# First attention of a gated cross-attention stack: a batch's token-major scores in one step, and VectorE's order

## The diff under test

TensorE makes a batch's token-major scores in all four row quarters at once, into banks 2, 3, 0 and 1; banks 2 and 3 also hold two quarters of the turned scores. It does so between the two parts of `attend`, which is split. The scores wait for the first exponentials of the batch two before, and the turned scores for the first maxima of the next batch. VectorE takes both maxima and the negation ahead of the addition of the output and the normalisation; `ln_apply` goes to the start of a group's first batch, `ln_stats` to the end of the group before, and the wait for the load of x ahead of the loop.

```diff
-    SC, ST, MISC, PV = (0, 1), (2, 3, 4, 5), 6, 7
+    SC, ST, MISC, PV = (2, 3, 0, 1), (2, 3, 4, 5), 6, 7
...
-        def scores(g, b, hf):
-            n = 2 * (g.n * T + b) + hf
+        def scores(g, b):
+            m = g.n * T + b
             pe.wait_ge(s["qT"], g.n + 1)
-            pe.wait_ge(s["KM"], g.n * T + b + 1)
-            wait(pe, s["max"], n)
-            for r in range(2):
-                p0 = (2 * hf + r) * ROWS
+            pe.wait_ge(s["KM"], m + 1)
+            wait(pe, s["max"], 2 * m)
+            wait(pe, s["exp"], 2 * m - 3)
+            for r in range(a.GROUPS):
+                p0 = r * ROWS
                 last = pe.matmul(k.bank(a.SC[r])[:, 0:HPR * S], a.qT[g.u][p0:p0 + ROWS, b * P:(b + 1) * P],
                                  a.KM[g.u][p0:p0 + ROWS, b, :, :], start=True, stop=True)
-            last.then_inc(s["scores"], 1)
+            last.then_inc(s["scores"], 2)
...
             wait(pe, s["exp"], 2 * m)
+            pe.wait_ge(s["max"], min(2 * m + 3, 2 * T * count))
...
+
+        def attend_sums(g, b):
+            m = g.n * T + b
             for j in range(HPR):
                 for r in range(a.GROUPS):
                     last = pe.matmul(k.bank(a.PV)[r * ROWS:(r + 1) * ROWS, P:2 * P], a.ones[:, j, :],
...
                 scores_turned(g, b)
-                if more2:
-                    scores(*a.slot(g, b + 2), 0)
...
                 if m > 0:
                     attend(*a.slot(g, b - 1))
                 if more2:
-                    scores(*a.slot(g, b + 2), 1)
+                    scores(*a.slot(g, b + 2))
+                if m > 0:
+                    attend_sums(*a.slot(g, b - 1))
...
-            src = k.psum[:, a.SC[0]:a.SC[0] + 2, 0:HPR * S].rearrange("p r (j s) -> p r j s", j=HPR)
-            dve.wait_ge(s["scores"], n + 1)
+            bank = a.SC[2 * hf]
+            src = k.psum[:, bank:bank + 2, 0:HPR * S].rearrange("p r (j s) -> p r j s", j=HPR)
+            dve.wait_ge(s["scores"], n + 2 - hf)
...
             for b in range(T):
+                if b == 0 and k.two_ahead(g):
+                    k.ln_apply(dve, g.next().next(), g.n + 2, a.xn)
                 if b + 2 < T or has_next:
                     maxima(*a.slot(g, b + 2), 0)
-                if b == 0 and k.two_ahead(g):
-                    if not has_prev:
-                        dve.wait_ge(k.s_x, 16 * k.X_LOADS)
-                    k.ln_stats(dve, g.next().next(), g.n + 2)
-                elif b == 1 and k.two_ahead(g):
-                    k.ln_apply(dve, g.next().next(), g.n + 2, a.xn)
+                    maxima(*a.slot(g, b + 2), 1)
+                    negate(*a.slot(g, b + 2))
+                if b == 1 and has_next:
+                    values(g.next())
                 if has_prev or b > 0:
                     dve.wait_ge(s["pv"], g.n * T + b)
                     if has_prev or b > 1:
                         add_output(*a.slot(g, b - 2))
                     normalise(*a.slot(g, b - 1))
-                if b + 2 < T or has_next:
-                    maxima(*a.slot(g, b + 2), 1)
-                    negate(*a.slot(g, b + 2))
-                if b == 1 and has_next:
-                    values(g.next())
+                if b == 3 and g.n + 3 < g.count:
+                    k.ln_stats(dve, Group(g.n + 3, g.count, g.base), g.n + 3)
...
+        dve.wait_ge(k.s_x, 16 * k.X_LOADS)
+        k.ln_stats(dve, first.next().next(), 2)
```

More of the change, by code:

```diff
@@ L498, in pe @@
         for b in range(2):
-            for hf in range(2):
-                scores(first, b, hf)
+            scores(first, b)
         pe.wait_ge(s["qT"], 2)
@@ L505, in pe @@
         attend(last, T - 1)
+        attend_sums(last, T - 1)
         output(last, T - 1)
```

## What the kernel has to compute

```python
qh = (q @ Wq.T + bq).reshape(B, Nq, H, D).transpose(0, 2, 1, 3)     # q = layernorm(x)
kh = (k @ Wk.T + bk).reshape(B, Nkv, H, D).transpose(0, 2, 1, 3)    # k = v = ctx
vh = (v @ Wv.T + bv).reshape(B, Nkv, H, D).transpose(0, 2, 1, 3)
attn = softmax(einsum('bhqd,bhkd->bhqk', qh, kh) * D ** -0.5, axis=-1)
out = einsum('bhqk,bhkd->bhqd', attn, vh).transpose(0, 2, 1, 3).reshape(B, Nq, C)
x = x + tanh(g_xattn[0]) * (out @ Wo.T + bo)
```

## Baseline

| | |
|---|---|
| time, median of 3 runs | 1994.8 us (1993.88 to 1996.05) |
| profiled execution: time, span of the slowest core | 1991.69 us, 1989.9 us |
| first and last start of L407, 64 batches | 24.1 and 410.8 us |
| 200 to 300 us: TensorE matmuls, VectorE, ScalarE, GpSimd busy | 96.52, 73.58, 57.55, 20.54 us |
| granted TensorE clock, 200 to 300 us | 1.00 |
| L407, four matmuls of two row quarters, at 204.20 us | 0.79 us |
| L616 VectorE, one group's values (four instructions), at 222.39 us | 0.88 us |
| L229 VectorE, a group's last three aggregates, at 212.61 us | 0.28 us |
| L243 VectorE, layer norm applied to one group (four instructions), at 217.25 us | 2.49 us |
| L243, mean of one instruction over the whole kernel | 450 ns |

### One profiled run, no edit

How to read it: one execution, slowest core, us unless ns; L and a number is a source line. 1 busy time by engine, 2 the same in 40 slices (tenths; PEclk the granted TensorE clock), 3 DMA queues, 4 the chain that set the end, 5 groups by cost and what they waited for, 6 DMA issues and landing times.

```text
span 1989.9 us, 48540 instructions; the slowest of 8 cores (1976.7 to 1989.9 us)
## 1 busy us (share of the span) xinstructions
PE 1861.5 (94%) x19766; PEld 1447.7 (73%) x19766; DVE 1307.6 (66%) x3588; ACT 1110.2 (56%) x1660; POOL 631.0 (32%) x650
## 2 busy tenths in 40 slices
PE   6999999969999999699999999999999697879999
PEld 3666666648888888577777777777777545667798
DVE  3677777655666664576677677777776487856653
ACT  2555555534444443477777777777777483424421
POOL 3222222104454554422333333333332203734300
PEclk9999999979999999899999999999999897989899
DMA  7000000015554443000000000000000000021000
GB/s 209 10 9 12 9 9 9 3 37 119 105 109 89 87 98 74 10 8 5 5 5 5 5 5 5 5 5 5 5 2 1 22 0 26 2 107 63 2 7 6
DMA packets 33028, 64.58 MB, mean 32 GB/s; under 512 B 5465, under 2 KB 10184, under 8 KB 32296
## 3 DMA queue, kind: packets, MB, share of 16 engines
q1 hardware_dynamic: 31712, 61.11, 12.7%
q10 hardware_dynamic: 1096, 0.37, 0.1%
HBM read 60.39 MB, written 1.08 MB: 31 GB/s over the span
## 4 chain that ended last, share of the span: by engine, by line
PE 65%; DVE 6%; issue 3%; ACT 2%; POOL 2%; DMA 1%; DVEq 0%; SPq 0%; POOLq 0%; ACTq 0%
PE psum L1100 7%; PE psum L1599 6%; PE psum L1551 5%; PE psum L1553 4%; PE psum L1552 4%; PE psum L1078 3%; PE psum L1080 3%; PE psum L1565 3%; PE psum L1079 3%; PE psum L1580 3%; PE psum L1625 3%; PE psum L2424 3%; PE psum L1589 3%; PE psum L2178 3%; PE psum L1632 3%
## 5 line engine op out<-in xcount | busy, mean ns | idle before, releaser
L1856 POOL TENSOR_TENSOR sb_arena<-sb_arena 128x1024 f32<-128x1024 f32 x64 | 122.0, 1906 | 440.8 <-DVE sb_arena L1940 440.8
L1183 POOL TENSOR_TENSOR sb_arena<-sb_arena 128x512 f32<-128x512 f32 x128 | 165.2, 1300 | 175.1 <-DVE sb_arena L1297 121.2
L1928 DVE TENSOR_REDUCE sb_arena<-sb_arena 77x16 f32<-77x1024 f32 (+1 forms) x128 | 154.2, 1205 | 70.0 <-ACT sb_arena L1717 49.7
L1297 DVE TENSOR_TENSOR sb_arena<-sb_arena,psum 128x512 f32<-128x512 f32 x144 | 97.5, 685 | 142.4 <-PE psum L1080 91.0
L1551 PE MATMUL psum<-sb_rounded 128*77 128x512 f32 (+1 forms) x384 | 182.3, 475 | 3.9 <-DVE sb_rounded L1921 3.9
L540 ACT ACTIVATE sb_arena<-psum 77x1024 f32<-77x1024 f32 x128 | 131.0, 1024 | 92.4 <-PE psum L427 92.4
L1156 ACT ACTIVATE sb_arena<-psum 128x512 f32<-128x512 f32 x144 | 86.1, 598 | 167.7 <-PE psum L1080 164.5
L1100 PEld LDWEIGHTS psum<-sb_f_down,sb_arena 128*128 128x128 f32 x1152 | 150.0, 192 | 16.9 <-POOL sb_arena L1183 6.2
L1100 PE MATMUL psum<-sb_f_down,sb_arena 128*128 128x128 f32 x1152 | 152.9, 276 | 2.7 <-POOL sb_arena L1183 2.6
L235 POOL TENSOR_TENSOR sb_ln_ve<-sb_ln_mom,sb_eps 128x4 f32<-128x4 f32 x72 | 20.3, 282 | 421.7 <-DVE sb_ln_mom L229 421.6
L1552 PE MATMUL psum<-sb_rounded 128*77 128x512 f32 (+1 forms) x384 | 151.9, 396 | 0.0
(11 more groups left out here) (318 smaller groups left out, 4483.5 us busy)
## 6 DMA issues: line engine op xcount, KB each, us to landing
sb_arena<-f_spread SPq DMA_DIRECT2D x32, 1024.0 KB
sb_arena<-in_ctx_T_dram SPq DMA_DIRECT2D x16, 154.0 KB, 2.2
sb_arena<-in_ctx_tok_dram SPq DMA_DIRECT2D x16, 154.0 KB
sb_x<-in_x_dram SPq DMA_DIRECT2D x2, 1216.0 KB, 18.0
sb_x_wide<-f_spread SPq DMA_DIRECT2D x4, 512.0 KB, 5.8
sb_arena<-f_spread SPq DMA_DIRECT2D x4, 512.0 KB, 7.5
sb_x_wide<-in_f_w_dram SPq DMA_DIRECT2D x1, 2048.0 KB, 12.4
sb_x<-in_f_w_dram SPq DMA_DIRECT2D x4, 512.0 KB, 6.4
```

Of the source, the lines that this page charges most:

```text
L1183: pool.tensor_tensor(f.h[c % f.ring], f.prod[c % 2], f.spread[g.u][:, c, :], ALU.mult).then_inc(s["h"], 1)
L1856: pool.tensor_tensor(q, q, f.inv[1].unsqueeze(2).broadcast_to([P, HEADS, f.hd]), ALU.mult).then_inc(s["qn"], 1)
L1928: dve.tensor_reduce(f.ss[j][0:n], f.sq[j][0:n].rearrange("p (h d) -> p h d", h=HEADS), AX, ALU.add).then_inc(s["ss" + e], 1)
```

## Expected

TensorE bounded the stage before; a 5.85 us loop through VectorE would bound it after. Groups gaining 0.6 us and losing 3.2 us lose about 39 us over 15 groups: 2032 us, 8 times in 10 between 1992 and 2052 us.

## Timing with the edit

Slower: a run takes 2.3% more time than it did.

The changed kernel takes about 2040 us against 1995.3 us (median of 5 runs) before. The ratio is 1.023, 95% interval 1.0213 to 1.0247: about 45 us slower. Three of its five runs had a die at a lowered clock and are left out; the other two are 2041.0 and 2039.7 us.

What follows compares the result with a forecast made beforehand.

Steps and rivals of the forecast that it cites:

- A pair of scores falls away on TensorE once a batch: TensorE, first attention: four quarters side by side save a pair's 0.79 us; TensorE alone would need about 5.2 us a batch.
- A loop through VectorE of 5.85 us closes, so that the pair gives almost nothing: Output, scores, maxima, negation, addition, normalisation, next output: 5.85 us a batch against about 6.0 before, a gain of 0.15 us.
- The values' 0.88 us stand inside the loop: TensorE's work on the values, once a group, now lengthens the loop through VectorE by 0.88 us.
- The layer norm comes 2.3 us late in each group: VectorE at a group's end: statistics, GpSimd's power and four applications take 4.5 us where 2.2 us are free.
- 15 groups lose 39 us: Sum over the stage: each group gains 0.6 us and loses 3.2 us; 15 groups lose about 39 us.
- TensorE still setting the pace at 5.3 us a batch: Rival: VectorE's steps overlap, statistics find room; 62 batches save some 43 us, about 1952 us; chance of over 0.2% faster 0.18.

## Review

### Why the prediction was right in its total and wrong in two of its terms

The main cause of the 45 us: the change puts VectorE's maxima, negation, addition and normalisation into one chain with TensorE's scores, so that TensorE waits ahead of its output matmuls (0.64 to 1.15 us in three of a group's four batches); a late layer norm lengthens these waits once a group; and TensorE's clock falls behind them. The chain alone takes away what the change saves on TensorE; the late layer norm and the clock are what made the kernel slower. The runs split the loss, 46 us by the ratios:

| what is undone in the changed kernel | measured against the kernel before | so it costs |
|---|---|---|
| nothing | 1.0230 | |
| TensorE's idling filled with matmuls nobody reads, clock 1.00 | 1.0109 | lowered clock: 24 us |
| the layer norm applied behind the normalisation, and the idling left then filled the same way, clock 1.00 | 1.0025 | late layer norm: 17 us |
| what remains | 1.0025 | the loop, net of the earlier start: 5 us, and the whole gain of the pair |

By the intervals of these ratios the 24 and the 17 us are each good to some 8 us, the 5 us to some 2. The traces give the second independently: a group at full clock takes 24.6 instead of 25.9 us, in 13 groups 17 us. Of what remains, the layer norm still has a part: applied behind the normalisation it makes a group's second batch 0.3 us longer, in 13 groups 4 us. With the layer norm moved and the waits not filled the ratio was 1.0121: the clock fell there too.

- **A pair of scores falls away on TensorE once a batch.** Right. Eight matmuls in four row quarters take 0.80 us, where four in two quarters took 0.79 us. The Trainium skill, "TensorEngine Tiling (Array Packing)", sections "Key Properties" and "Gotcha 1: PSUM Pressure", says that different tiles can work in parallel, and that row tiles must not use one PSUM bank at the same time. The trace agrees, here with four banks.
- **A loop through VectorE of 5.85 us closes, so that the pair gives almost nothing.** Right: 5.87 to 5.89 us at full clock in the batches without the values' work or the layer norm. With the layer norm moved and 0.58 us taken off the second maximum, the batches without the values' or the queries' work fell to 5.24 to 5.31 us. With the other costs gone, the kernel stood 0.25% above the one before.
- **The values' 0.88 us stand inside the loop.** Right: the batch with them takes 6.70 us, 0.83 us more than its neighbours. Against the kernel before it loses little there, where this batch took 6.60 us; the loss lies in the first batch of a group (5.98 to 7.49 us) and the third (5.58 to 5.89 us).
- **The layer norm comes 2.3 us late in each group.** The mechanism was right, the size too large: the batch takes 7.49 us, 1.62 us more. The four applications were priced at 450 ns each, the mean of the whole kernel, 1.8 us in all. They took 1.11 us, with GpSimd idle at that moment.
- **15 groups lose 39 us.** This sum was too large. A group at full clock went from 24.02 to 25.95 us, 1.9 us and not 2.6 us, and there were 13 such groups between the first and the last output matmul: 25 us. The stage's last batches, without layer norm, lost some 6 us more. The first output matmul, some 5 us earlier than before by the middle of the eight cores, takes part of it back, and the prediction had no term for it: with the clock held at 1.00 the kernel was 22 us slower than before, not 39 us.
- **Left out: TensorE's clock.** The prediction read TensorE's waits only as time lost, with the clock at 1.00 as before. The granted clock fell to 0.84 between 200 and 300 us, and eight score matmuls took 1.41 instead of 0.80 us there. With matmuls that nobody reads put into TensorE's idling the clock stayed at 1.00 and the kernel took 24 us less, more than half of the loss. This missing cost happened to make up for the sum that was too large, so the forecast of 2032 us came near 2040 us partly by luck. The Trainium skill, "TensorE: Matmul & The Clock Gate", section "What's actually happening", says that the clock is halved or not by how busy TensorE has been of late. The trace agrees: the level was 0.50 behind waits of 0.56 and 1.51 us in one batch, and between 60 and 400 us the mean was 1.00 on all eight cores once matmuls that nobody reads stood in the idling.

The rival that was named, TensorE still setting the pace at 5.3 us a batch, did not come about: that pace was seen only when part of the second maximum was left out.

### What to carry to other kernels

Before work is taken off the busiest engine, go once around the chain that the new order closes, through every engine's fixed list, and compare its length with what that engine needs: here 5.88 us against the 5.24 us at which TensorE no longer waited. A dependent pair of steps with another engine between them (statistics, power, application) needs other work put in between, and not beside the place where that chain is tight. And where TensorE was busy enough to run at full clock, price its new waits twice: as time lost, and as slower matmuls behind them; filling the waits with matmuls that nobody reads shows in one run how much of the second there is.

### What the runs showed of the hardware

- Filling TensorE's idling with matmuls that nobody reads made the kernel faster by 24 us at 16 more instructions a group. Small waits suffice for the lower clock: between 60 and 400 us none that ended on VectorE was longer than 1.51 us on any core. In the kernel before, the longest was 0.53 us until near the end of that stretch, where one took 0.90 us, and the clock was 1.00. It is not known from these runs why some groups with the same waits kept 1.00.
- VectorE's layer norm application (one input in SBUF and a scalar for each partition) depends strongly on what GpSimd does: four took 1.11 us alone, 2.88 us beside GpSimd's masking of the keys and the addition behind it and, with the second maximum shortened, up to 3.44 us. The maxima, which read PSUM, kept 0.79 to 0.80 us each in either case. The Trainium skill, "SBUF — State Buffer", section "Who interferes with whom", says that such an operation can enter a mode in which it contends with GpSimd for the ports that the two share, and that a reduction never contends on this chip. These rows agree. The 2.49 us in the kernel before, beside the end of the same masking and the addition, fit in. That this is what held the second batch at 7.02 instead of 6.70 us rests on the traces: in the same kernel a group without a layer norm kept 6.70 us. It was not run by itself.
